# Weighted sums of gathered rows moved to TensorE, all mode evictions to ScalarE, and the selection work placed anew

## The chip, the cores and the metric

One core of a Trainium2 chip runs the whole program in one launch. The metric is the device time of that launch in microseconds (us), lower is better. Engines are named TensorE (PE in the profile, its weight loads PEld), VectorE (DVE), ScalarE (ACT), GpSimd (POOL) and the DMA queue of SyncE (SP). All data are float32.

## What is computed

Input x is 64 images of 64x64 pixels with 3 channels. The reference, cut to what matters:

```python
# tower: Fourier layers on every image
h = layer_norm(x @ fc0_w + fc0_b)                  # 32 channels
for i in range(4):
    x1 = spectral_conv(h, w1[i], w2[i])            # rfft2, 24x12 modes mixed over channels, irfft2
    h = layer_norm(x1 + conv1x1(h)); if i < 3: h = gelu(h)
h = fc3(gelu(fc2(gelu(fc1(h)))))                   # one number a pixel: (64, 64, 64)
# attention over the 64 rows of an image, width 64
h = layernorm(h + attn(h))
# product-key memory, 8 heads
sim = q_pk . keys                                  # per head two lists of 64 scores
s0, i0 = top_k(sim[0], 16); s1, i1 = top_k(sim[1], 16)
scores, at = top_k(s0[:, None] + s1[None, :], 16)  # 16 of 256 pairs
w = softmax(scores); index = i0 + 64 * i1
k = sum_k w[k] * keys_table[index[k]]; v = sum_k w[k] * values_table[index[k]]
h = layernorm(h + softmax(q k^T, causal) v @ Wo)
```

The two tables lie side by side in memory, so one gathered row holds 64 key and 64 value numbers.

## The kernel before, in words

**Tower.** The images go in 8 groups of 8. A group has five stages: four with a step phase and a mode phase, and a last one. A step phase has 25 slots (16 steps and 9 slots in which the pipeline drains); its work is layer norm, the inverse and forward transforms along rows and transposes (lines 275 to 323). The mode phase has five parts in turn, named f3, mix, ts, hi and t3 (PE lines 407, 425, 437, 447 and 459), with 6, 12, 6, 6 and 8 items. Each item fills a PSUM bank: even items one of two "a" banks, which ScalarE empties (`even`, lines 560 to 587), odd items one of two "b" banks, which VectorE empties (`odd`, lines 704 to 723). An item waits until the item two places back in its own pair of banks was emptied. The last stage has 26 slots (fc1, fc2, fc3 and gelu).

**Ffn.** Attention and memory work on tiles of 128 rows (two images), four to a group, 32 in all. A tile goes through PRE (load, small attention, `top16` on sims and candidates, the one-hot "pick" of the 16 indices), then GpSimd gathers 16 rows for each of 8 heads with one indirect DMA each (line 1084, 128 rows of 128 numbers, into one of GB = 2 buffers `gb`), then the weighted sum, then POST (the big attention, residual, norm, store). A gather of a head waits for the sum of the head two places back (`s_ws`), and a tile's first one for its indices (`s_idx`). The weighted sum of a head is 16 ScalarE scalings in place ("scale", line 1194), one VectorE add of halves ("fold", 1338) and three smaller adds ("sum", 1344 and 1348).

**The order.** Every engine runs one instruction stream, tower and Ffn mixed by hand. Each tower slot ends with `slot()`, in which the engine issues the Ffn events that the planner put there. `tile_events` gives each event a time, in tiles, counted from the start of the group in which the tile is handled (a group is four tiles long; a tile's group runs one group behind the tower that makes it). `timetable` turns times into slots by two tables of slot weights: TIME for scale, fold and sum, ROOM for PRE and POST. Of the 178 slots of a group, 100 lie in step phases, 52 in mode phases (13 each) and 26 in the last stage; those of a mode phase come after the items that MODE_SLOTS names. All events of group 7's tiles that don't fit in a tower group go to the tail, in order of time, with no tower beside them. All Ffn matmuls ("jobs", list JOBS, 20 to a tile) use one PSUM bank, `bank(3)`: a job waits on PE until the bank was read after the job before it (line 1096), and since PE is in order, the tower's matmuls wait behind it.

The indices were ready in the plan just before the first sum: PRE of tiles 1 to 3 of a group runs from -0.85 to 0.08, that of tile 0 from -0.15 to 0.08, the scalings from 0.13 on, and POST from 1.0 to 2.2:

```python
start, end = (-0.15, 0.08) if first else (-0.85, 0.08)
...
events.append((0.13 + (u + (p + 1) / PARTS) / HEADS, "scale%d%d" % (u, p)))
events += [(0.15 + (u + 1) / HEADS, "fold%d" % u), (0.16 + (u + 1) / HEADS, "sum%d" % u)]
...
ROOM = slot_ends(1.0, 2.0, 0.2, {"f3": 0.7, "mix": 3.5, "ts": 0.5, "hi": 0.7, "t3": 0.7}, (1.0, 1.5, 2.0))
```

Line 425 multiplies the modes (four tiles of the array, 32 rows by 64 columns); its results go to `m2`, quarter by quarter of the partitions (lines 571 and 715), so that line 437 adds real and imaginary parts by contraction. Line 356 (fc3) puts four products with 32 columns of weights at partitions 0, 32, 64 and 96 of one bank.

Of the kernel before, what the change touches and what calls it, by code (L numbers as in the profile page):

```python
# [30 lines left out]
BANK = 512  # L31
# [51 lines left out]
def build(nc, c, d, hs, kvd, out):  # L83
# [22 lines left out]
    m2 = dk[:, 0:6 * 8 * 48]  # L106
# [8 lines left out]
    def take(n):  # L115
# [5 lines left out]
                                          take(64))  # L121
# [123 lines left out]
    def _(pe):  # L245
# [13 lines left out]
        def stage(kind, g, st, slot):  # L259
# [173 lines left out]
            for n in range(N_TS):  # L433
                out, full = ring(n, A_TS, B_TS)
                for m in range(4):
                    at = n * 384 + m * 96
# [42 lines left out]
    def _(act):  # L479
# [5 lines left out]
        def stage(kind, g, st, slot):  # L485
# [74 lines left out]
            def even(name, total, a0):  # L560
                for n in range(total):
                    if n % 2 == 0:
                        act.wait_ge(s_aF, ab + a0 + n // 2 + 1)
                        yield n, a_bank[(a0 + n // 2) % 2]
# [3 lines left out]
            for n, src in even("f3", N_F3, A_F3):  # L568
                A(f3_dst(xs, n), f3_src(src), ACT.Identity).then_inc(s_aD, 1)
            for n, src in even("mix", N_MIX, A_MIX):  # L570
                for part in range(4):
                    done = A(mix_dst(m2, n, part), mix_src(src, part), ACT.Identity)  # L572
                if n == 0:
# [5 lines left out]
                    done = A(m2[0:32, 0:384].rearrange("p (m z) -> p m z", z=48)[:, :, 0], src[0:32, 0:8],  # L579
                             ACT.Identity, bias=dcs[:, :])  # L580
                done.then_inc(s_aD, 1)
            for n, src in even("ts", N_TS, A_TS):
                A(ts_dst(ss, n), ts_src(src), ACT.Identity).then_inc(s_aD, 1)
            for n, src in even("hi", N_HI, A_HI):
                A(hi_dst(ci, n), hi_src(src), ACT.Identity).then_inc(s_aD, 1)
            for n, src in even("t3", N_T3, A_T3):
                A(gi[0:96, n * BANK:(n + 1) * BANK], src[0:96, :], ACT.Identity).then_inc(s_aD, 1)
# [16 lines left out]
    def _(dve):  # L604
# [9 lines left out]
        def stage(kind, g, st, slot):  # L614
# [89 lines left out]
            def odd(name, total, b0):  # L704
                for n in range(total):
                    if n % 2 == 1:
                        dve.wait_ge(s_bF, bb + b0 + n // 2 + 1)
                        yield n, b_bank[(b0 + n // 2) % 2]
                    if n in MODE_SLOTS[name]:
                        slot()  # L710

            for n, src in odd("f3", N_F3, B_F3):
                V.tensor_copy(f3_dst(xs, n), f3_src(src)).then_inc(s_bD, 1)
# [4 lines left out]
            for n, src in odd("ts", N_TS, B_TS):  # L718
                V.tensor_copy(ts_dst(ss, n), ts_src(src)).then_inc(s_bD, 1)
            for n, src in odd("hi", N_HI, B_HI):  # L720
                V.tensor_copy(hi_dst(ci, n), hi_src(src)).then_inc(s_bD, 1)
            for n, src in odd("t3", N_T3, B_T3):
                V.tensor_copy(gi[0:96, n * BANK:(n + 1) * BANK], src[0:96, :]).then_inc(s_bD, 1)
# [27 lines left out]
def mix_dst(m2, n, part):  # L751
    pair, k12 = n // 4 * 2 + n % 2, n // 2 % 2
    return m2[32 * part:32 * part + 32, pair * 384:(pair + 1) * 384].rearrange("p (m k r) -> p k r m", m=8, k=24)[
# [3 lines left out]
def mix_src(bank, part):  # L757
    half = part % 2
    return bank[32 * part:32 * part + 32, 0:CHUNK_MODES * 32].rearrange(
        "p (k v r m) -> p v k r m", k=CHUNK_MODES, v=2, r=2)[:, half]  # L760
# [663 lines left out]
```

## Time and profile before

| | us |
|---|---|
| median of 3 runs | 6926.85 (6919.14 to 6928.48) |
| the profiled execution, its own time | 6917.17 |
| its span, first to last instruction | 6915.3 |
| TensorE / VectorE / ScalarE / GpSimd busy | 4916.3 / 4543.7 / 3998.5 / 4080.6 |
| mean granted TensorE clock | 0.765 of 2.4 GHz |

A clock of 1.00 in a row is 2.4 GHz and 0.50 is 1.2 GHz. The trace has two matmul records, and two weight loads, for each float32 matmul of the program: 24 matmuls of ts are x48. A busy share is an average over stages with different limits, so the rows below go stage by stage. In rows of windows the columns are: the window, its length, busy time with instruction count in brackets of PE, PEld, DVE, ACT and POOL, the granted clock, the share of the DMA engines and GB/s.

### The profile page before, as it was taken

What the parts mean: (1) busy time and instruction counts of PE and PEld (TensorE: products, weight loads), DVE (VectorE), ACT (ScalarE), POOL (GpSimd) and SP (SyncE); (2) the same over time, 40 slices, a digit from 0 to 9 for tenths busy, and PEclk for the clock granted to TensorE, in tenths of its full rate; (3) what the DMA queues carried; (4) which work ended last, traced back from release to release, by engine and by line L of the source; (5) the groups of instructions that cost most, each with busy time, mean ns of one, the idle gap of its engine ahead of it and who ended that gap; (6) DMA issues with size and microseconds to landing.
All of it is one profiled execution on the core that took longest, in us unless ns stands there. A gap on an engine that the chain in (4) does not pass through costs nothing.

```text
span 6915.3 us, 135962 instructions
## 1 busy us (share of the span) xinstructions
PE 4916.3 (71%) x44522; PEld 3840.7 (56%) x44522; DVE 4543.7 (66%) x14790; ACT 3998.5 (58%) x9660; POOL 4080.6 (59%) x4100
## 2 busy tenths in 40 slices
PE   8887778767786877877787778867788677861111
PEld 7864667366663766456663666546664566721111
DVE  5556777577775767576775777667775767764441
ACT  5554566755675656745666556755667456662322
POOL 0002667656674677746675666745776566757775
PEclk9897877867787878867788778867788677885555
DMA  1000222111221122212221222211221112211111
GB/s 40 22 15 28 58 67 64 46 53 56 62 62 42 56 62 61 58 48 57 60 64 41 58 64 60 58 40 55 61 63 55 51 55 60 62 37 51 52 52 42
DMA packets 182081, 362.74 MB, mean 52 GB/s; under 512 B 88000, under 2 KB 90048, under 8 KB 181184
## 3 DMA queue, kind: packets, MB, share of 16 engines
q0 software_dynamic: 131072, 268.70, 14.1%
q1 hardware_dynamic: 50256, 84.79, 3.9%
q8 instruction: 377, 6.18, 0.4%
q14 instruction: 376, 3.08, 0.2%
HBM read 351.10 MB, written 2.10 MB: 51 GB/s over the span
## 4 chain that ended last, share of the span: by engine, by line
PE 33%; DVE 27%; issue 14%; POOL 14%; ACT 11%; DMA 1%; DVEq 1%; ACTq 0%; SPq 0%; POOLq 0%
POOL ffn L1084 14%; PE psum L437 4%; PE psum L312 3%; DVE dk L716 3%; PE psum L425 3%; DVE ffn L1241 3%; PE psum L344 3%; PE psum L296 2%; PE psum L283 2%; ACT ffn L1194 2%; PE psum L447 2%; PE psum L407 2%; PE psum L284 2%; DVE ffn L1344 2%; DVE ffn L1320 2%
## 5 line engine op out<-in xcount | busy, mean ns | idle before, releaser
L1084 POOL DMA_INDIRECT ffn<-in_kv,ffn x4096 | 4080.4, 996 | 2797.9 <-issue 1860.8
L1194 ACT ACTIVATE ffn<-ffn 128x128 f32<-128x128 f32 x4096 | 1300.0, 393 | 823.3 <-DMA ffn<-in_kv,ffn 819.5
L623 DVE TENSOR_REDUCE ssq<-sq 128x16 f32<-128x512 f32 x640 | 437.3, 683 | 467.9 <-ACT yz L497 405.9
L296 PE MATMUL psum<-cst,yz 128*128 128x128 f32 x2560 | 455.5, 306 | 404.0 <-ACT h L504 231.5
L296 PEld LDWEIGHTS psum<-cst,yz 128*128 128x128 f32 x2560 | 322.3, 156 | 694.7 <-issue 404.6
L283 PEld LDWEIGHTS psum<-wconv,h 128*128 128x128 f32 x4096 | 532.2, 201 | 238.4 <-ACT yz L497 165.8
L283 PE MATMUL psum<-wconv,h 128*128 128x128 f32 x4096 | 591.0, 290 | 77.6 <-ACT yz L497 75.0
L494 ACT ACTIVATE sq<-psum 128x512 f32<-128x512 f32 x640 | 379.2, 592 | 420.6 <-PE psum L284 243.0
L312 PE MATMUL psum<-cst,pl 128*128 128x96 f32 x4096 | 578.3, 290 | 1.0 <-DVE pl L662 0.9
L312 PEld LDWEIGHTS psum<-cst,pl 128*128 128x128 f32 x4096 | 549.1, 209 | 5.3 <-issue 3.3
L425 PE MATMUL psum<-xg,wm 32*64 32x32 f32 x18432 | 487.6, 277 | 82.8 <-DVE dk L716 47.4
L284 PE MATMUL psum<-xg,cst 96*128 96x512 f32 x1024 | 543.6, 613 | 0.0
L425 PEld LDWEIGHTS psum<-xg,wm 32*64 32x64 f32 x18432 | 469.1, 204 | 120.6 <-issue 118.6
L1338 DVE TENSOR_TENSOR ffn<-ffn 128x1024 f32<-128x1024 f32 x256 | 313.1, 1223 | 295.1 <-ACT ffn L1194 285.9
L572 ACT ACTIVATE dk<-psum 32x192 f32<-32x192 f32 x768 | 373.3, 486 | 223.2 <-PE psum L425 198.9
L662 DVE COPY pl<-psum 128x512 f32<-128x512 f32 x512 | 351.1, 686 | 222.1 <-PE psum L312 219.0
L716 DVE COPY dk<-psum 32x192 f32<-32x192 f32 x768 | 366.9, 478 | 158.9 <-PE psum L425 122.7
L654 DVE TENSOR_TENSOR yz<-yz,rs 128x512 f32<-128x512 f32 x640 | 437.0, 683 | 4.0
L504 ACT ACTIVATE h<-psum,lnc 128x512 f32<-128x512 f32 x512 | 397.6, 777 | 70.0 <-PE psum L296 66.5
L497 ACT ACTIVATE yz<-psum 128x512 f32<-128x512 f32 x640 | 378.8, 592 | 0.0
L437 PE MATMUL psum<-cst,dk 128*96 128x64 f32 x1536 | 253.7, 368 | 162.7 <-DVE dk L716 132.3
L1176 ACT ACTIVATE ffn<-psum 128x512 f32<-128x512 f32 (+1 forms) x352 | 166.9, 474 | 340.4 <-PE psum L1130 76.7
(145 smaller groups left out, 8923.0 us busy)
## 6 DMA issues: line engine op xcount, KB each, us to landing
wm<-in_modes SPq DMA_DIRECT2D x192, 384.0 KB
ffn<-in_kv,ffn POOLq DMA_INDIRECT x4096
tower<-pl SPq DMA_DIRECT2D x512, 2.0 KB
h<-in_x SPq DMA_DIRECT2D x64, 48.0 KB
ffn<-in_consts SPq DMA_DIRECT2D x1, 1497.0 KB, 8.8
ffn<-tower SPq DMA_DIRECT2D x32, 32.0 KB
out<-ffn SPq DMA_DIRECT2D x32, 32.0 KB, 2.3
cst<-in_consts SPq DMA_DIRECT2D x1, 818.0 KB, 4.4
```

The source lines that it names most:

```text
L283: mm(y[:, j * P:(j + 1) * P], blk, w, start=(j == 0), stop=False, skip_group_check=True)
L284: last = mm(y, fwi[0:96, (r % 2) * P:(r % 2 + 1) * P], gi[0:96, at:at + BANK], start=False, stop=True, skip_group_check=True)
L296: last = nc.tensor.transpose(t_bank[:, j * P:(j + 1) * P], z[:, j * P:(j + 1) * P], ident)
L312: last = mm(a_bank[at % 2][:, j * 96:(j + 1) * 96], p[:, j * P:(j + 1) * P], fw, start=True, stop=True)
L425: last.append(mm(out, wm[rows, w0:w0 + 64], xs[rows, x0:x0 + 32], start=True, stop=True))
L437: last = mm(out[0:96, m * 64:(m + 1) * 64], m2[:, at:at + 96], cbd2, start=True, stop=True)
L504: A(pixel_run(h, i // 8, i), t_bank.rearrange("p (j x) -> p j x", x=P), fn, scale=lnc[:, 0:1], bias=lnc[:, 1:2]).then_inc(s_h, 1)
L623: V.tensor_reduce(ssq[:, b * 64 + (i % 4) * 16:b * 64 + (i % 4 + 1) * 16], sq[:, (i % 2) * BANK:(i % 2 + 1) * BANK].rearrange("p (a c) -> ...
L654: V.tensor_tensor(z, z, r, ALU.mult).then_inc(s_z, 1)
L716: last = V.tensor_copy(mix_dst(m2, n, part), mix_src(src, part))
L1084: self.nc.gpsimd.indirect_dma_start(out=self.gb[:, at:at + 128], out_offset=None, in_=self.d["kv"], in_offset=bass.IndirectOffsetOnAxis(ap ...
L1194: last = A(row, row, ACT.Identity, scale=self.wt[:, n * TOPK + k:n * TOPK + k + 1])
```

## The change

- The weighted sum of a head becomes 16 matmuls ("sum", a PE job), in four groups of four that lie side by side in 32-column strips of the array, with 128 gathered numbers as the moving side and a block of weights from `wb` as the stationary one, added in PSUM; ScalarE copies the sum to `kv`. VectorE builds each block ("block", 128x512). The 16 scalings, the fold and the adds go.
- For this, indices and weights change their layout once a tile: VectorE spreads them ("spread", "wspread", 128x1024), TensorE turns them ("turn", "wturn", 8 matmuls each with 16 moving columns), and VectorE or ScalarE copies them out. One indirect DMA still fetches 128 rows.
- In the mode phase ScalarE empties all banks; VectorE has only Ffn events there. A mix item is copied in 2 instructions of 128 partitions and not in 4 of 32; the two halves are then added by two matmuls each in ts, 48 where there were 24.
- PRE of all tiles runs from 0.04 to 0.88, the sums from 0.97 to 1.98, POST from 1.9 to 2.97; ROOM has other weights.
- The semaphore waits for the shared bank follow the job before (own signals for turn, wturn, sim and sum).

The diff, cut to its core:

```diff
-    m2 = dk[:, 0:6 * 8 * 48]
+    m2 = [dk[:, k * 768:(k + 1) * 768] for k in range(4)] + [xg[:, 2304 + k * 768:3072 + k * 768] for k in range(2)]
...
-                    last = mm(out[0:96, m * 64:(m + 1) * 64], m2[:, at:at + 96], cbd2, start=True, stop=True)
+                    for half in range(2):
+                        at = half * 384 + m * 96
+                        last = mm(out[0:96, m * 64:(m + 1) * 64], m2[n][:, at:at + 96],
+                                  cbd2[:, half * 64:(half + 1) * 64], start=(half == 0), stop=(half == 1))
...
-            for n, src in even("mix", N_MIX, A_MIX):
-                for part in range(4):
-                    done = A(mix_dst(m2, n, part), mix_src(src, part), ACT.Identity)
+            for n, src, done_sem in ring("mix", N_MIX, A_MIX, B_MIX):
+                for half in range(2):
+                    done = A(mix_dst(m2, n, half), mix_src(src, half), ACT.Identity)
...
-            for n, src in odd("mix", N_MIX, B_MIX):
-                for part in range(4):
-                    last = V.tensor_copy(mix_dst(m2, n, part), mix_src(src, part))
-                last.then_inc(s_bD, 1)
...
+            for name in MODE_SLOTS:
+                for _ in MODE_SLOTS[name]:
+                    slot()
...
-       + ["pick%d%s" % (n, x) for n in range(3) for x in ("eq", "mul", "sum")])
+       + ["pick%d%s" % (n, x) for n in range(3) for x in ("eq", "mul", "sum")] + ["spread", "turn", "wspread", "wturn"])
...
-POST = [("h1Tq", 1.0), ("qT", 1.1), ("kT", 1.35), ("s0", 1.45), ("s1", 1.55), ("expa", 1.83), ("pT0", 1.87),
-        ("o0", 1.9), ("pT1", 1.93), ("o1", 1.96), ("oT", 2.0), ("res2", 2.05), ("ln2", 2.08), ("store", 2.2)]
+POST = [("h1Tq", 1.9), ("qT", 2.0), ("kT", 2.2), ("s0", 2.3), ("s1", 2.4), ("expa", 2.65), ("pT0", 2.69),
+        ("o0", 2.73), ("pT1", 2.77), ("o1", 2.81), ("oT", 2.85), ("res2", 2.88), ("ln2", 2.91), ("store", 2.97)]
...
-    start, end = (-0.15, 0.08) if first else (-0.85, 0.08)
+    start, end = 0.04, 0.88
...
-    events += [(0.02, "expw"), (0.06, "norm")] if first else [(-0.17, "expw"), (-0.12, "norm")]
+    events += [(0.65, "expw"), (0.69, "norm")]
...
+        events += [(0.97 + u / HEADS, "block%d" % u), (0.98 + (u + 1) / HEADS, "sum%d" % u)]
...
-ROOM = slot_ends(1.0, 2.0, 0.2, {"f3": 0.7, "mix": 3.5, "ts": 0.5, "hi": 0.7, "t3": 0.7}, (1.0, 1.5, 2.0))
+ROOM = slot_ends(0.3, 1.5, 0.1, {"f3": 3.0, "mix": 3.0, "ts": 5.0, "hi": 3.0, "t3": 2.5}, (1.0, 1.5, 2.5))
...
+        elif kind[0:3] == "sum":
+            u = int(kind[3])
+            pe.wait_ge(self.s_gath[u % GB], t * (HEADS // GB * 256) + 256 * (u // GB + 1))
+            self.settled(pe)
+            pe.wait_ge(self.s_block, t * HEADS + u + 1)
...
+        elif kind in ("turn", "wturn"):
+            for u in range(HEADS):
+                last = mm(b[:, u * 16:(u + 1) * 16], self.oh[:, u * P:(u + 1) * P], self.eighth, start=True, stop=True)
+        elif kind[0:3] == "sum":
+            u = int(kind[3])
+            for n in range(4):
+                for q in range(4):
+                    at = 4 * q + n
+                    last = mm(b[32 * q:32 * q + 32, 0:P], self.wb[:, (u % 2) * 512 + at * 32:(u % 2) * 512 + at * 32 + 32],
+                              self.gb[:, (u % GB) * 2048 + at * P:(u % GB) * 2048 + (at + 1) * P],
+                              start=(n == 0), stop=(n == 3))
...
-                last = A(row, row, ACT.Identity, scale=self.wt[:, n * TOPK + k:n * TOPK + k + 1])
-            last.then_inc(self.s_u, 1)
...
+            A(dst, b[:, 0:P].rearrange("p (w x) -> p w x", w=2), ACT.Identity).then_inc(self.s_ws, 1)
...
+                dve.wait_ge(self.s_ws, t * HEADS + u - 1 + GB)
...
+            V.tensor_tensor(dst, wt.unsqueeze(3).broadcast_to([P, 4, 4, 32]), place, ALU.mult).then_inc(self.s_block, 1)
```

## Rows read from the trace of the kernel before

**Rows 1.** The page: busy tenths of GpSimd, and the granted clock, in 40 equal slices.

```profile
POOL 0002667656674677746675666745776566757775
PEclk9897877867787878867788778867788677885555
```

**Rows 2.** Windows: group 0 (tower alone), stage 3: steps, modes; then its last stage.

```profile
344.40:407.80 63.40, 60.25 (x441) 50.47 (x439) 41.39 (x97) 37.49 (x71) 0.00 (x0) 1.00 0.06 20
407.80:453.20 45.40, 39.00 (x729) 36.72 (x730) 19.73 (x36) 20.25 (x40) 0.00 (x0) 0.70 0.10 28
453.20:586.30 133.10, 110.55 (x575) 45.29 (x574) 56.38 (x163) 78.45 (x136) 0.00 (x0) 0.94 0.01 4
```

**Rows 3.** Windows of group 4: steps and modes of stages 0 to 3, last stage.

```profile
2971.00:3092.30 121.30, 80.47 (x479) 71.83 (x475) 94.34 (x354) 63.50 (x156) 52.41 (x53) 0.70 0.15 42
3092.30:3153.70 61.40, 43.55 (x742) 40.27 (x742) 48.05 (x226) 31.98 (x81) 41.06 (x43) 0.64 0.24 68
3153.70:3256.30 102.60, 75.56 (x500) 62.28 (x499) 73.95 (x167) 63.26 (x164) 57.28 (x57) 0.87 0.17 49
3256.30:3323.10 66.80, 51.44 (x766) 46.18 (x767) 43.57 (x196) 35.16 (x87) 45.05 (x48) 0.62 0.24 66
3323.10:3416.10 93.00, 73.45 (x487) 60.09 (x485) 79.60 (x220) 63.74 (x161) 64.75 (x59) 0.91 0.20 56
3416.10:3480.50 64.40, 49.41 (x771) 44.80 (x772) 37.33 (x136) 35.12 (x87) 48.30 (x50) 0.68 0.25 71
3480.50:3568.20 87.70, 71.01 (x478) 57.58 (x476) 79.23 (x278) 64.79 (x162) 67.28 (x68) 0.94 0.22 64
3568.20:3619.50 51.30, 43.21 (x750) 41.08 (x750) 33.44 (x63) 32.86 (x81) 36.87 (x36) 0.67 0.25 72
3619.50:3769.40 149.90, 119.48 (x607) 50.40 (x605) 76.87 (x215) 107.94 (x237) 99.99 (x103) 0.90 0.18 49
```

**Rows 4.** Windows: group 1; the tail up to its second gather, its gathers, its end.

```profile
586.30:1371.00 784.70, 596.53 (x5483) 465.59 (x5479) 554.07 (x1825) 484.77 (x1162) 509.71 (x512) 0.79 0.20 57
6186.00:6227.20 41.20, 8.72 (x40) 6.71 (x36) 38.26 (x189) 11.98 (x35) 0.94 (x1) 0.55 0.01 2
6227.20:6878.00 650.80, 96.81 (x343) 74.01 (x343) 236.48 (x966) 192.79 (x622) 495.35 (x511) 0.50 0.19 52
6878.00:6915.30 37.30, 14.26 (x56) 11.77 (x56) 9.20 (x26) 6.85 (x24) 0.80 (x1) 0.50 0.02 5
```

**Rows 5.** Groups by line and form: shapes, count, busy us, mean ns, idle before, its releasers.

```profile
L1194 ACT ACTIVATE ffn<-ffn 128x128 f32<-128x128 f32 x4096 | 1300.0, 393 | 823.3 <-DMA ffn<-in_kv,ffn 819.5
...
L283 PE MATMUL psum<-wconv,h 128*128 128x128 f32 x4096 | 591.0, 290 | 77.6 <-ACT yz L497 75.0
...
L1338 DVE TENSOR_TENSOR ffn<-ffn 128x1024 f32<-128x1024 f32 x256 | 313.1, 1223 | 295.1 <-ACT ffn L1194 285.9 <-DVE ffn L1258 1.1 <-DVE ffn L1239 1.1
...
L1344 DVE TENSOR_TENSOR ffn<-ffn 128x512 f32<-128x512 f32 x256 | 176.9, 691 | 10.6 <-DVE ffn L1241 1.1
...
L587 ACT ACTIVATE xg<-psum 96x512 f32<-96x512 f32 x128 | 72.3, 587 | 43.4 <-PE psum L459 43.4
```

**Rows 6.** Timeline: line 356's four 32-column matmuls, right behind a full-width one of line 1130.

```profile
6185.02 0.11 PEld L356 LDWEIGHTS psum<-z2x,cst 128*32 128x32 f32 x2 [0.33 <-issue]
6185.02 0.62 PE L356 MATMUL psum<-z2x,cst 128*32 128x512 f32 x2
...
6185.49 0.60 PE L356 MATMUL psum<-dk,cst 128*32 128x512 f32 x2
```

**Rows 7.** Windows inside group 0's stage-3 modes: ts, hi, t3.

```profile
432.20:440.60 8.40, 7.92 (x48) 7.75 (x48) 1.26 (x3) 1.14 (x3) 0.00 (x0) 0.50 0.01 2
440.60:449.50 8.90, 7.99 (x24) 6.32 (x24) 2.37 (x3) 2.43 (x3) 0.00 (x0) 0.70 0.00 0
449.50:453.20 3.70, 3.58 (x33) 3.61 (x34) 2.08 (x4) 2.09 (x4) 0.00 (x0) 1.00 0.00 0
```

**Rows 8.** Timeline of the mode phase: an Ffn job, its idle time ahead ended by a ScalarE eviction.

```profile
3439.05 2.04 PE L1125 MATMUL psum<-ffn 64*128 64x128 f32 x8 [1.28 <-ACT ffn L1176]
```

More of the change, by code:

```diff
@@ L806, in dft_constants @@
     cbd = np.kron(np.eye(4), np.eye(WIDTH) - 1.0 / WIDTH)
-    cbd2 = np.kron(np.kron(np.eye(2), np.ones((2, 1))), np.eye(WIDTH) - 1.0 / WIDTH)
+    halves = [np.kron(np.eye(2), np.eye(2)[:, [r]]) for r in range(2)]
+    cbd2 = np.kron(np.concatenate(halves, 1), np.eye(WIDTH) - 1.0 / WIDTH)
     pad = lambda m, n: np.concatenate([m, np.zeros((P - m.shape[0], n))], 0) if m.shape[0] < P else m
@@ L884, in tile_events @@
 def tile_events(tile):
-    first = tile % TILES == 0
-    start, end = (-0.15, 0.08) if first else (-0.85, 0.08)
+    start, end = 0.04, 0.88
     events = [(start - 0.03, "hin")]
     events += [(start + (end - start) * n / len(PRE), kind) for n, kind in enumerate(PRE)]
-    events += [(0.02, "expw"), (0.06, "norm")] if first else [(-0.17, "expw"), (-0.12, "norm")]
+    events += [(0.65, "expw"), (0.69, "norm")]
     for u in range(HEADS):
-        for p in range(PARTS):
-            events.append((0.13 + (u + (p + 1) / PARTS) / HEADS, "scale%d%d" % (u, p)))
-        events += [(0.15 + (u + 1) / HEADS, "fold%d" % u), (0.16 + (u + 1) / HEADS, "sum%d" % u)]
+        events += [(0.97 + u / HEADS, "block%d" % u), (0.98 + (u + 1) / HEADS, "sum%d" % u)]
     events += [(at, kind) for kind, at in POST]
@@ L922, in timetable @@
     for at, kind, tile in EVENTS:
-        sums = kind[0:4] in ("fold", "scal") or kind[0:3] == "sum"
+        sums = kind[0:4] in SUMS
         g, part = divmod(at, TILES * UNIT)
@@ L939, with own_signal @@
 TABLE = timetable()
+def own_signal(kind):
+    return kind in ("turn", "wturn", "sim0", "sim1") or kind[0:3] == "sum"
 def slot_order(g):
-    slots, jobs, count = [[] for _ in range(SLOTS)], 0, 0
+    slots, jobs, reads, count = [[] for _ in range(SLOTS)], 0, 0, 0
+    before = None
     for s, at, kind, tile in TABLE:
+        if kind in JOBS:
+            free, before = before, (kind, tile)
         if s // SLOTS == g:
-            slots[s % SLOTS].append((kind, tile - TILES * g, jobs))
-            jobs += kind in JOBS
+            off = tile - TILES * g
+            if kind in JOBS:
+                back = None if free is None else (free[0], free[1] - TILES * g)
+                slots[s % SLOTS].append((kind, off, jobs, reads, back))
+                jobs += 1
+                reads += not own_signal(kind)
+            else:
+                slots[s % SLOTS].append((kind, off, None, None, None))
             count += links(kind)
-    return slots, jobs, count
+    return slots, jobs, reads, count
 ORDER_0, ORDER_1, ORDER_G, ORDER_T = slot_order(0), slot_order(1), slot_order(2), slot_order(GROUPS)
```

194 lines of the change are left out of this document (103 added, 91 removed).

## The prediction

> **What bounds the kernel now.** I read the page's slices first, then windows cut at the phases, then groups by line. The slices [rows 1] show three regimes: in the first three slices GpSimd does nothing (the tower alone), then seven groups repeat, and in the last four GpSimd stays at 7 tenths or so while the clock has fallen to half. No share of busy time names a bound, so the phases are taken one by one.
>
> The tower alone [rows 2] takes 63.4 us for a step phase, with PE busy 60.25 at full clock; 45.4 us for a mode phase, with PE at 39.0; 133.1 for the last stage. PE bounds all three. With the Ffn beside it [rows 3] the same phases take 404.6 us (four step phases: 121.3, 102.6, 93.0, 87.7), 243.9 (four mode phases) and 149.9, together 798.4. In the step phases PE is busy 300.5 of 404.6, VectorE 327.1 and ScalarE 255.3; VectorE, at 90% in the last of the four, is the nearest to a bound, and the wait for gathers adds to it (ScalarE's scalings waited 819.5 us for gathers over the run [rows 5]). In the tail GpSimd is the bound: 512 gathers in 650.8 us [rows 4], 1.27 us each with the issue gap, 20.3 us a head, while ScalarE and VectorE mostly wait.
>
> The whole is 586.3 us up to the end of group 0 [rows 2], 784.7 for group 1 [rows 4], about 800 for each of groups 2 to 7, of which group 4 in rows 3 stands for all, and 729.3 for the tail [rows 4]. The profiled execution took 6917.2 us, 1.9 of it outside the span; the median of the runs is 9.7 higher (0.14%). A measurement here can tell about 0.2% from no change.
>
> **The planner, worked.** With the new times and ROOM weights I put every PE job of a group in its slot. Before there were 80: 44 in step phases, 21 in mode phases, 15 in the last stage. Now there are 120: 45 in step phases, 16 of them sums; 59 in mode phases, 10 of them sums; 16 in the last stage, 6 of them sums. So PE's extra jobs go where PE has its lowest clock. Group 1 has 91 where it had 67, since tiles come later by 0.8 of a tile; what it lacks lands in the tail.
>
> **Unloaded engines.** Of a group's 32 heads, ScalarE loses 512 scalings, 162 us at 0.317 each (1300.0 over 4096) [rows 5], and gains 32 sum copies, about 12. VectorE loses the fold (39 us), the 512-wide adds (22) and the smaller ones, and gains 32 blocks of the shape 128x512, 22 us at 0.691 each [rows 5], and 8 spreads of 128x1024, 10 us at 1.223. It also loses half the mode evictions, 79 us at 19.73 a stage [rows 2], which ScalarE takes. Neither stays near a bound in the step phases.
>
> **Step phases.** Base 4 x 63.4 = 253.6 [rows 2]. Sums: line 356 is the nearest thing, four 32-column products side by side. Its eight records (two to a product) lie in two rounds 0.47 us apart [rows 6] for 512 columns, so the four strips run together, and a round of 128 columns is about 0.12. A sum has eight such rounds, plus 0.33 of idle time at the change from a full-width matmul to a 32-column one [rows 6]: 1.3 us at full clock, 2.1 at half. The lower bound is half of that; the upper bound is no overlap at all, 32 records of about 0.144 (line 283's busy time over its count [rows 5]), 4.6 us. I take 1.3, as the shapes are closest to line 356. So: 16 sums, 20.8; 29 other jobs at 1.2 us, 34.8 (before it was 59.5 us of PE for 44 jobs at a lower clock [rows 2, 3]); 12 us for handoffs, 0.4 each.
>
> The Trainium skill (TensorEngine Tiling, Key Properties) says that a change of tiling mode drains the array, which speaks against this change, since each sum is two such changes. By that rule, the trace agrees: the 0.33 us of rows 6 stand at such a change. Without it a sum would be 1.0 us and a group 10 us shorter.
>
> A further wait is new. PE now waits for a whole head's 16 gathers, where ScalarE waited for four. For tile 1 of a group "turn" falls in step slot 20 and "sum0" in slot 22 of the same phase, two slots or some 6 us later, but a gather takes 20.3 [rows 4]; PE, with the tower's steps behind it, waits 14 us. For tile 2 the same pair is in f3's second and mix's third slot, and costs 6. Bounds: 0 and 20 each. Step phases: 253.6 + 20.8 + 34.8 + 12 + 14 = 335, 69 less than 404.6.
>
> **Mode phases.** Base 4 x 45.4 = 181.6. Then:
> - ts doubled: 24 matmuls more, 7.9 us at the half clock that holds there [rows 7]. But the clock comes back some 13.7 us after ts begins (the 0.70 of hi means 5.3 of its 8.9 us at half clock [rows 7]); with ts 16 us long, its last 2 us and all of hi would be at full clock, which gives some 3.3 back. I take 4.6, bounds 0 and 7.9; four times, 18.
> - t3 is evicted by ScalarE alone, 8 x 0.587 = 4.7 [rows 5] against PE's 3.6 [rows 7]: 1.1, four times, 4.4. The other parts stay under PE: both engines together spend 40 us on a mode phase's evictions [rows 2], half the mix copies go, and so f3, mix, ts and hi cost ScalarE some 24 us where they cost PE 35. A mix copy of 128 partitions is taken to cost what one of 32 does, as both move 192 numbers a partition, so two do the work of four.
> - 10 sums at 2.1, 21. 49 other jobs at 1.5 us, 73.5: the 21 jobs before raised PE's busy time from 156.0 to 187.6 [rows 2, 3].
> - 21 jobs share a slot with the one before and must wait for its eviction: 1.0 us each, 21, between nothing, where the eviction is done in time, and the 1.28 of idle time ahead of a job of today [rows 8].
> - In three slots h1T stands right behind the layer norm of its tile, a VectorE chain of about 4 us, which PE now waits for: 10.5. The gather wait: 6.
>
> Together 336, 92 more than 243.9. What is queued behind each of these waits is the mode ring itself, as PE has nothing else to issue. VectorE, with some 30 us of Ffn work in each mode phase and nothing else, gets ahead here, and its late evictions, part of the 56 us that PE idles in the mode phases of rows 3, go; the base of rows 2 has 26 us of idle time and none of them.
>
> **Last stage.** 16 jobs for 15, 6 of them sums, less ScalarE work beside gelu (108 us busy, 79 in the tower alone [rows 2, 3]): no change, bounds -6 and +10. It is covered by the 22 us that PE idles there in rows 2.
>
> **Tail.** At the end of group 7 tile 3's indices are five slots old, about one head. Seven heads of it remain, 7 x 20.3 = 142 us, then 32 heads as before. The 41.2 us before the first gathers [rows 4] go, since tile 28's selection (some 72 us) hides under those seven heads. 101 more. The end of 37.3 us stays: four scalings, a fold and the adds behind the last gather go (some 4 us by rows 5), and the sum, its copy and the qT job that now comes behind it take about the same. Say 100, bounds 80 and 110.
>
> **The sum.** A group: -69 + 92 + 0 = +23.5. Seven groups +164.5. Group 1 has 29 jobs fewer than a later one, not 13: -30. Group 0, ts and t3: +23. Tail: +100. In all +258, and 6917.2 + 258 = 7175.
>
> **Rivals.**
> - *Mode phases absorb the jobs* (faster). With VectorE free, the jobs fill PE's idle time, and handoffs, the layer-norm waits and both gather waits vanish: -51.5 a group, so -28 a group in all, 6917 - 196 + 93 = 6814. For it: rows 3 show a stage of 51.3 us with three jobs, only 6 above the base. Against: 9 or 10 jobs made stage 2 19 us longer, and now it gets 16, and stage 3 gets 21. It decides from -13 a group, where groups and tail cancel. Chance 0.33.
> - *Step phases don't fall as far* (slower still). PE's clock stays near the 0.70 of the first phase in rows 3 because of the gather wait and the sums: 35 us more a group, 7420. Chance 0.10.
> - *The sums do not overlap*: 4.6 us and not 1.3 to 2.1, some 90 a group, 7800. The change then doesn't do what it is for. Chance 0.05.
> - *A wash*: group gain and tail cancel, within 0.2% of 6917. Chance 0.04.
>
> My forecast, slower by PE's mode phases and the later tail, has 0.48. Slower in all 0.63, same 0.04, faster 0.33. The range reaches to the first two rivals, 6810 to 7440; the bounds of the terms (half the jobs' handoffs, ts at 7.9, a sum at half its price) lie inside it.
>
> **What would show it.** Right: step phases near 84 us with VectorE near 55; stage 3's mode phase the longest, near 100, with PE over 80% and the clock at 0.5 to 0.6; PE waits for a gather of over 10 us before sum0 of tile 1; a tail of about 830. Wrong: mode phases under 70 us, sums over 3 us, a clock in ts and mix near 1.0, or a tail near 730.

## The result, and the profile after

The changed kernel takes 7064.59 us, median of 4 runs (7057.14 to 7072.96), against 6924.70 for the kernel before (4 runs, 6919.14 to 6928.48): a ratio of 1.0203, 95% interval 1.0185 to 1.0221. It is 140 us slower. The forecast was 7175, slower, in a range of 6810 to 7440. The profiled execution took 7071.65, its span 7069.8 (before 6915.3), so 154.5 more by the spans.

The page's slices, as in rows 1. GpSimd has four empty slices at the start where there were three, and it now ends with five at 7 tenths or so where there were four; the clock at half covers the same last slices, five where it was four.

```profile
POOL 0000656675666655665666655576566655677775
PEclk9888877887787877888788777978778877855555
```

Windows of group 0 (tower alone), to be laid beside rows 2 and 7: stage 3's steps, its modes, the last stage, then mix, ts, hi and t3 inside those modes. The columns are those of rows 2.

```profile
367.60:431.00 63.40, 60.28 (x441) 50.48 (x439) 40.70 (x96) 38.31 (x73) 0.00 (x0) 1.00 0.06 20
431.00:483.30 52.30, 46.62 (x778) 44.30 (x779) 0.00 (x0) 24.25 (x52) 0.00 (x0) 0.67 0.08 25
483.30:595.30 112.00, 98.58 (x545) 38.52 (x543) 48.05 (x103) 76.70 (x131) 0.00 (x0) 1.00 0.01 4
...
437.60:454.90 17.30, 14.13 (x576) 13.67 (x576) 0.00 (x0) 8.89 (x26) 0.00 (x0) 0.61 0.24 72
...
454.90:471.00 16.10, 15.59 (x96) 15.43 (x96) 0.00 (x0) 2.28 (x6) 0.00 (x0) 0.50 0.00 1
471.00:479.60 8.60, 7.64 (x24) 6.06 (x24) 0.00 (x0) 4.85 (x6) 0.00 (x0) 0.73 0.00 0
479.60:483.30 3.70, 3.67 (x34) 3.70 (x35) 0.00 (x0) 3.02 (x7) 0.00 (x0) 1.00 0.02 4
```

The steps are unchanged. The mode phase grew by 6.9; ts alone grew by 7.7 (8.4 before, [rows 7]); VectorE does nothing in it and ScalarE, alone, is busy for 24.25, less than half. The last stage is 21 us shorter, since a tile's selection no longer stands in it.

Windows of group 4, answering to rows 3: steps and modes of stages 0 to 3, then the last stage, then the whole group.

```profile
2967.50:3056.30 88.80, 78.66 (x610) 70.09 (x601) 53.16 (x163) 42.75 (x84) 66.15 (x69) 0.79 0.23 69
3056.30:3117.60 61.30, 55.82 (x878) 51.90 (x878) 37.02 (x196) 30.51 (x74) 38.92 (x39) 0.69 0.22 64
3117.60:3211.50 93.90, 84.14 (x639) 69.55 (x639) 51.49 (x122) 42.81 (x85) 69.72 (x70) 0.87 0.21 62
3211.50:3281.60 70.10, 63.65 (x915) 57.11 (x916) 35.10 (x245) 27.84 (x60) 38.60 (x42) 0.66 0.20 57
3281.60:3387.10 105.50, 82.04 (x638) 69.34 (x636) 61.41 (x131) 47.19 (x101) 53.94 (x54) 0.84 0.15 46
3387.10:3466.90 79.80, 69.80 (x898) 62.21 (x899) 20.13 (x143) 28.60 (x63) 46.85 (x50) 0.59 0.20 57
3466.90:3549.30 82.40, 72.44 (x613) 59.71 (x612) 65.36 (x211) 45.87 (x97) 55.94 (x56) 0.94 0.20 60
3549.30:3640.40 91.10, 71.11 (x952) 64.12 (x945) 21.64 (x96) 30.17 (x67) 52.60 (x55) 0.66 0.19 54
3640.40:3776.50 136.10, 118.88 (x792) 53.48 (x794) 91.49 (x311) 86.46 (x160) 84.10 (x84) 0.96 0.16 44
...
2967.50:3776.50 809.00, 696.55 (x6918) 557.50 (x6913) 436.81 (x1612) 382.19 (x784) 506.82 (x514) 0.80 0.19 56
```

Added up, with rows 3 and the forecast beside them (all us of group 4):

| us | before | forecast | after |
|---|---|---|---|
| four step phases | 404.6 | 335 | 370.6 |
| four mode phases | 243.9 | 336 | 302.3 |
| last stage | 149.9 | 150 | 136.1 |
| group | 798.4 | 822 | 809.0 |

One cut in these windows matters. Stage 0's mode phase ends here with the last matmul of t3 (3117.6), but two Ffn jobs that stand in that slot run until 3124.9, with 2.97 us of waiting between them, and so fall into the next window. Counted to their slot, as the forecast counts jobs, the step phases are 362.5 and the mode phases 311.0; the kernel before has no job at that cut.

VectorE is near no bound any more (65.4 of 82.4 in the busiest step phase), and neither is ScalarE. PE is: 696.6 of 809.0.

Windows of group 1 and of the tail (whole, then up to the end of the last gather, then the rest), answering to rows 4.

```profile
595.30:1352.90 757.60, 654.78 (x6499) 522.42 (x6499) 419.18 (x1560) 368.15 (x732) 389.63 (x395) 0.80 0.17 49
...
6209.80:7069.80 860.00, 247.03 (x1951) 196.16 (x1941) 245.23 (x1177) 64.84 (x213) 620.07 (x631) 0.50 0.17 49
...
6209.80:7032.60 822.80, 228.79 (x1855) 181.10 (x1845) 238.67 (x1155) 58.39 (x191) 620.07 (x631) 0.50 0.18 51
7032.60:7069.80 37.20, 18.24 (x96) 15.06 (x96) 6.56 (x22) 6.45 (x22) 0.00 (x0) 0.50 0.01 3
```

The whole, by these windows and rows 2 and 4: group 0 +9.0, group 1 -27.1, groups 2 to 7 together +41.9 (4856.9 from 1352.9 to 6209.8, against 4815.0), tail +130.7 (860.0 against 729.3). That is 154.5. **Five sixths of the loss is the tail.**

What PE waited for in group 4: engine, line, what released it, then us in total, times, and the longest.

```profile
PE psum L1184 <- DMA ffn<-in_kv,ffn: 21.5, 2, 13.3
PE psum L283 <- ACT yz L499: 8.8, 7, 3.2
PE psum L1144 <- DVE ffn L1260: 7.7, 4, 3.5
PE psum L1178 <- DVE ffn L1400: 7.1, 3, 3.3
```

The first line is the wait for a whole head's gathers that the forecast put at 14 and 6: 13.3 in stage 2's steps and 8.2 in stage 3's modes. In the timeline the sum after it stands alone with PE idle for 13.32 us while GpSimd gathers, and it is slow because the clock fell meanwhile (granted 0.50 over this sum); two other sums of the same group, in stage 0's steps, show its cost at full clock (granted 1.00 over both).

```profile
3024.45 1.03 PE L312 MATMUL psum<-cst,pl 128*128 128x96 f32 x8
3025.41 1.08 PE L1184 MATMUL psum<-ffn 128*32 128x128 f32 x32
...
3049.92 1.03 PE L312 MATMUL psum<-cst,pl 128*128 128x96 f32 x8
3051.06 1.08 PE L1184 MATMUL psum<-ffn 128*32 128x128 f32 x32
...
3377.26 1.93 PE L1184 MATMUL psum<-ffn 128*32 128x128 f32 x32 [13.32 <-DMA ffn<-in_kv,ffn]
```

Groups by line and form (columns as in rows 5): the sums, the blocks, the mix copies.

```profile
L1184 PE MATMUL psum<-ffn 128*32 128x128 f32 x8192 | 374.2, 340 | 765.0 <-DMA ffn<-in_kv,ffn 648.6 <-issue 36.8 <-ACT ffn L1211 34.2
...
L577 ACT ACTIVATE dk<-psum 128x192 f32<-128x192 f32 x512 | 191.7, 510 | 279.7 <-PE psum L425 267.5 <-issue 12.2
L1387 DVE TENSOR_TENSOR ffn<-ffn 128x512 f32<-128x512 f32 x256 | 175.9, 689 | 207.9 <-ACT ffn L1227 162.9 <-ACT ffn L1221 9.2 <-DVE ffn L1327 7.5
```

A sum costs 374.2 over 256, 1.46 us in the mean. That is 0.046 a record, where line 283's full-width ones take 0.144 [rows 5], so the four strips overlap. The blocks cost what a 128x512 add did.

### The profile page after: what moved, and what is told of

The parts are those of the page before. It is cut to its first block, busy times and chain, and to the rows that moved or that the text cites. A ratio compares the mean times of both kernels' runs of the same rounds, so it can differ in the third digit from the quotient of the medians.

```text
span 7069.8 us, 153028 instructions
## 1 busy us (share of the span) xinstructions
PE 5620.8 (80%) x55274; PEld 4495.7 (64%) x55274; DVE 3502.3 (50%) x12902; ACT 3055.9 (43%) x6268; POOL 4036.1 (57%) x4100
## 4 chain that ended last, share of the span: by engine, by line
PE 63%; POOL 12%; issue 10%; ACT 8%; DVE 7%; DMA 1%; DVEq 0%; ACTq 0%; POOLq 0%; SPq 0%
POOL ffn L1097 12%; PE psum L438 7%; PE psum L425 6%; PE psum L283 6%; PE psum L312 6%; PE psum L284 5%; PE psum L296 4%; PE psum L1184 4%; PE psum L344 3%; PE psum L449 3%; PE psum L303 3%; PE psum L275 3%; PE psum L407 2%; PE psum L336 2%; PE psum L323 1%
## 5 line engine op out<-in xcount | busy, mean ns | idle before, releaser
L1097 POOL DMA_INDIRECT ffn<-in_kv,ffn x4096 | 4035.9, 985 | 2996.2 <-issue 2012.3
L1184 PE MATMUL psum<-ffn 128*32 128x128 f32 x8192 | 374.2, 340 | 765.0 <-DMA ffn<-in_kv,ffn 648.6
L1184 PEld LDWEIGHTS psum<-ffn 128*32 128x32 f32 x8192 | 287.8, 135 | 856.6 <-issue 851.8
L1227 ACT ACTIVATE ffn<-psum 128x128 f32<-128x128 f32 x256 | 71.4, 279 | 1009.2 <-PE psum L1184 1007.0
L296 PE MATMUL psum<-cst,yz 128*128 128x128 f32 x2560 | 428.7, 293 | 33.5 <-DVE yz L659 14.9
L1271 DVE MAX8 ffn<-ffn 128x8 f32<-128x64 f32 (+1 forms) x1536 | 205.5, 206 | 315.7 <-ACT ffn L1209 272.6
L438 PE MATMUL psum<-cst,dk 128*96 128x64 f32 x2048 | 335.8, 368 | 30.4 <-ACT xg L577 30.4
L438 PEld LDWEIGHTS psum<-cst,dk 128*96 128x96 f32 x2048 | 330.1, 279 | 36.3 <-ACT xg L577 32.7
```

Source lines behind the costliest of these rows:

```text
L296: last = nc.tensor.transpose(t_bank[:, j * P:(j + 1) * P], z[:, j * P:(j + 1) * P], ident)
L438: last = mm(out[0:96, m * 64:(m + 1) * 64], m2[n][:, at:at + 96], cbd2[:, half * 64:(half + 1) * 64], start=(half == 0), stop=(half == 1))
L1097: self.nc.gpsimd.indirect_dma_start(out=self.gb[:, at:at + 128], out_offset=None, in_=self.d["kv"], in_offset=bass.IndirectOffsetOnAxis(ap ...
L1184: last = mm(b[32 * q:32 * q + 32, 0:P], self.wb[:, (u % 2) * 512 + at * 32:(u % 2) * 512 + at * 32 + 32], self.gb[:, (u % GB) * 2048 + at ...
```

## The experiments

Ratios are to the kernel before on the same chip (medians 6920.74, 6925.82 and 6919.99 on the three chips). Diffs of the first five kernels and of late_stagger are against the changed kernel; the others say against which.

### The mode phase as before (undo_modes)

```diff
-            for n, src, done_sem in ring("mix", N_MIX, A_MIX, B_MIX):
-                for half in range(2):
-                    done = A(mix_dst(m2, n, half), mix_src(src, half), ACT.Identity)
+            for n, src in even("mix", N_MIX, A_MIX):
+                for part in range(4):
+                    done = A(mix_dst(m2, n, part), mix_src(src, part), ACT.Identity)
...
+            for n, src in odd("mix", N_MIX, B_MIX):
+                for part in range(4):
+                    last = V.tensor_copy(mix_dst(m2, n, part), mix_src(src, part))
```

f3, ts, hi and t3 likewise, and ts is 24 matmuls again.

> The changed kernel with the mode phase of before: both engines empty the banks, mix copies in four parts, 24 matmuls in ts. Theory A (TensorE bounds the mode phases, and doubling ts costs 7.7 us in each of 32): the ts phase falls from 16.2 to 8.5 us, VectorE's late copies give a part back in the stages with much selection, in all 6850 to 6920 us. Rival B (VectorE had to be free of evictions for the mode phases to hold the new jobs): stages 2 and 3 grow by more than ts gives, 7060 us or more.

Measured: 7129.24, ratio 1.0300 (1.0279 to 1.0321), so 65 us slower than with the changed mode phase. Theory A missed and rival B came. In group 0 its mode phase is as before, some 7 us a stage shorter. In group 4, with the Ffn beside it, PE waits for VectorE's odd banks. Two lines of PE's waits in group 4 (columns as before):

```profile
PE psum L437 <- DVE dk L716: 11.7, 3, 6.7
...
PE psum L459 <- DVE dk L721: 6.1, 4, 2.5
```

The window of stage 0's mix in group 4 shows VectorE; it has 29.90 us of work in 32.80:

```profile
3058.20:3091.00 32.80, 18.48 (x617) 17.18 (x616) 29.90 (x177) 12.83 (x28) 23.02 (x25) 0.57 0.32 88
```

So the part that makes the tower alone slower (ts twice as long) makes the loaded groups faster: VectorE's copies no longer queue behind selection work. This run undoes three things at once (the engine, the packing and the doubled ts); the next one takes them apart. A stage's mix is 31.1 us in groups 2 to 6 of the changed kernel and 38.5 here. The Trainium skill (TensorEngine Tiling, PSUM Bottleneck) advises to empty PSUM with both ScalarE and VectorE. By that rule this kernel should be the faster one; the trace agrees only while VectorE has nothing else, in group 0, and the 65 us go against it once VectorE has a queue of its own.

### One engine, but packed as before (ts_single)

```diff
-                for half in range(2):
-                    done = A(mix_dst(m2, n, half), mix_src(src, half), ACT.Identity)
+                for part in range(4):
+                    done = A(mix_dst(m2, n, part), mix_src(src, part), ACT.Identity)
...
-                    for half in range(2):
-                        at = half * 384 + m * 96
-                        last = mm(out[0:96, m * 64:(m + 1) * 64], m2[n][:, at:at + 96],
-                                  cbd2[:, half * 64:(half + 1) * 64], start=(half == 0), stop=(half == 1))
+                    at = n * 384 + m * 96
+                    last = mm(out[0:96, m * 64:(m + 1) * 64], m2[:, at:at + 96], cbd2, start=True, stop=True)
```

> The changed kernel with ScalarE alone in the mode phase, but mix copies in four parts of 32 partitions and 24 matmuls in ts. Theory A (ts is a plain addition to TensorE's time, ScalarE has room): ts 8.5 us in place of 16.2, mix up by 1 to 3 us, 6870 to 6940 us. Rival C (the ring becomes bound by ScalarE, whose mix copies double from 9 to 18 us a stage): mix in group 0 above 23 us where it was 17.4, 7000 us or more.

Measured: 7105.19, ratio 1.0258 (1.0241 to 1.0275), about 40 us slower than with the doubled ts (a difference of 0.0055 between the ratios). Theory A missed and rival C came, with mix in group 0 at 26.0. The window is mix in group 0's stage 3, to be read beside the 17.30 of the changed kernel:

```profile
441.50:467.50 26.00, 14.14 (x576) 13.64 (x576) 0.00 (x0) 23.53 (x50) 0.00 (x0) 0.57 0.16 48
```

ScalarE, with 48 copies of 32 partitions, is busy for 23.53 and PE waits for it. Copies of 128 partitions win 8.7 us in mix and the second half of ts costs 7.7. The doubled ts is the price at which one engine can keep up.

This kernel and undo_modes differ only in the engines that empty the banks. In group 0 two engines are faster: undo_modes has this mix in 18.30 us.

```profile
416.70:435.00 18.30, 14.16 (x576) 13.70 (x576) 11.48 (x24) 12.01 (x26) 0.00 (x0) 0.61 0.24 68
```

Over the whole run they are slower, 7129.24 against 7105.19, and the intervals of the two ratios don't touch. So about 24 of undo_modes' 65 us come from giving VectorE half of the banks again, and about 40 from giving up the wide copies with their doubled ts.

### Selection, sums and attention placed as before (undo_place)

```diff
-    start, end = 0.04, 0.88
+    first = tile % TILES == 0
+    start, end = (-0.15, 0.08) if first else (-0.85, 0.08)
...
-        events += [(0.97 + u / HEADS, "block%d" % u), (0.98 + (u + 1) / HEADS, "sum%d" % u)]
+        events += [(0.15 + u / HEADS, "block%d" % u), (0.16 + (u + 1) / HEADS, "sum%d" % u)]
```

POST, ROOM, expw and norm as before too.

> The changed kernel with the times and slot weights of before (selection from -0.85 or -0.15 to 0.08, sums from 0.15 on, old POST). Theory A: the tail goes back from 858 to some 730 us, group 0's last stage gets its 20 us back, mode phases lose jobs that step phases gain at full clock, group period within 15 us of 809: 6920 to 7040 us. Rival B (the new placement is what shortened the step phases): period 830 or more, 7100 us or more.

Measured: 6935.62, ratio 1.0025 (1.0006 to 1.0044). Theory A held. Almost the whole loss is gone: the tail is 738.2 us and not 860. Up to the tail nothing is gained: it starts at 6212.3 in this trace and at 6209.8 in that of the changed kernel, since groups 2 to 6 are shorter (802.0 in the mean against 809.0) and groups 0 and 1 longer. The window is stage 0's steps of group 4 and the line is PE's longest wait there: the first tile's indices are turned late, and PE stands for 16.5 us before the turn.

```profile
3010.40:3133.30 122.90, 89.01 (x639) 79.31 (x635) 86.82 (x326) 44.63 (x88) 54.84 (x56) 0.71 0.16 43
```

```profile
PE psum L1179 <- DVE ffn L1371: 18.1, 2, 16.5
```

### Scalings and adds in place of the sums (undo_sums), and each part alone

In undo_sums the 16 scalings, fold and adds are back, at times that fit the new placement:

```diff
-        events += [(0.97 + u / HEADS, "block%d" % u), (0.98 + (u + 1) / HEADS, "sum%d" % u)]
+            events.append((0.93 + (u + (p + 1) / PARTS) / HEADS, "scale%d%d" % (u, p)))
+        events += [(0.95 + (u + 1) / HEADS, "fold%d" % u), (0.96 + (u + 1) / HEADS, "sum%d" % u)]
```

> Weighted sums by ScalarE and VectorE as before, with the new placement (sums moved by 0.8 of a tile with it) and ScalarE alone in the mode phase. Theory A (TensorE is the bound, so 1.5 us of it for each of 256 sums and 48 us for turning cost more than the freed engines give): 6950 to 7060 us, not slower than the changed kernel. Rival B (freeing ScalarE of 512 scalings a group is what pays): step phases back near 100 us, mode phases near 95, 7200 us or more.

Measured: 7189.48, ratio 1.0383 (1.0366 to 1.0400). The sums on TensorE are worth some 125 us in this placement (129 by the medians over the kernel before). Theory A missed; rival B was near, with 98 us for a step phase, but a mode phase came to 75 in the mean, and not 95.

only_sums is the kernel before with the sums, only_modes with the new mode phase, only_place with the new times (each the same edits as above, applied to the kernel before).

> The kernel before with the sums on TensorE alone: old mode phase on two engines, old times. From the runs so far: undoing the mode part of the changed kernel cost 65 us, and the old placement with the other two parts gave 6936. If the parts simply add: 6990 to 7010 us. If VectorE, freed of folds and adds, carries its mode copies in time (there are fewer selection steps in the mode phases of the old placement), ts at 8.5 us decides: 6800 to 6900 us.

> The kernel before with the mode phase on ScalarE alone and ts doubled, sums and times as before. If the parts add (undoing the sums cost the changed kernel 125 us): 7040 to 7080 us, since ScalarE has 162 us of scalings a group beside the copies. If ScalarE was idle enough: 6900 to 6960 us.

> The kernel before with the new times and slot weights alone (scale, fold and sum moved by 0.8 of a tile with them). If the parts add (the placement cost the other two parts 129 us, 122 of them in the tail): 7040 to 7070 us. If the placement needs the freed VectorE of the mode part (VectorE's copies late behind the selection that now lies in the mode phases): the period over 850 us and 7250 us or more.

All three came out between the two ranges that were expected of them (6972.84, 6995.26 and 7199.52).

Medians less that of the kernel before on the same chip, and, from the one profiled execution of each, the lengths of a group (mean of 2 to 6) and of the tail:

| sums | modes | placement | us | ratio, interval | group | tail |
|---|---|---|---|---|---|---|
| | | | 0 | | 802.1 | 729 |
| x | | | +47 | 1.0054 (1.0033, 1.0074) | 813.9 | 739 |
| | x | | +69 | 1.0104 (1.0087, 1.0121) | 808.9 | 731 |
| | | x | +274 | 1.0401 (1.0381, 1.0422) | 831.5 | 852 |
| x | x | | +15 | 1.0025 (1.0006, 1.0044) | 802.0 | 738 |
| x | | x | +209 | 1.0300 (1.0279, 1.0321) | 822.7 | 857 |
| | x | x | +269 | 1.0383 (1.0366, 1.0400) | 825.5 | 852 |
| x | x | x | +140 | 1.0203 (1.0185, 1.0221) | 809.0 | 860 |

No part is a gain on its own. Sums and modes pay for each other: together they cost 15, apart 47 (37 by the ratio) and 69. The placement costs 125 on top of both, nearly all of it what it adds to the tail (860 less 738), and 274 alone.

### The sums later (late_sums)

The gather wait is one of placement: the sum comes before its head's rows can be there. All blocks and sums 0.07 of a tile later:

```diff
-        events += [(0.97 + u / HEADS, "block%d" % u), (0.98 + (u + 1) / HEADS, "sum%d" % u)]
+        events += [(1.04 + u / HEADS, "block%d" % u), (1.05 + (u + 1) / HEADS, "sum%d" % u)]
```

> The changed kernel with blocks and sums 0.07 of a tile later, nothing else. Theory A (TensorE's two waits for a tile's first gather, 21.5 us a group, are on the path, since the tower stands behind them): both go, the period falls by 12 to 20 us in seven groups, 6930 to 6980 us; the tail stays, as GpSimd bounds it from the same start. Rival (the waits only move: other sums wait, or the steps take the time for something else): 7040 to 7080 us.

Measured: 6855.86, ratio 0.9894 (0.9878 to 0.9911), **209 us faster than the changed kernel and 1.1% faster than the kernel before**. The theory had the direction right and about half of the size (6930 to 6980). The row is group 4 whole, to be read beside the 809.00 of the changed kernel; of the two lines of PE's waits in it the first is now the largest in total that an Ffn job has, and the second is what is left of the gather wait.

```profile
2886.90:3661.90 775.00, 681.57 (x6912) 543.13 (x6908) 437.05 (x1612) 381.04 (x784) 510.79 (x515) 0.82 0.22 59
```

```profile
PE psum L1184 <- ACT ffn L1211: 7.3, 7, 1.6
...
PE psum L1184 <- DMA ffn<-in_kv,ffn: 1.8, 3, 1.1
```

Of the 34.0 us that this group is shorter, 19.0 are idle time of PE (93.4 against 112.4) and 15.0 are busy time of the same matmuls, at a granted clock of 0.82 and not 0.80. The wait seems to cost nearly as much again in clock as in time (seems, since the shift also moved jobs between phases, and the clock could not be held). In the trace the sum behind the 13.32 of idle time takes 1.93 against 1.08.

### Controls: is it lateness, or the gather wait?

before_late: the kernel before, with scalings, folds and adds 0.07 later.

```diff
-            events.append((0.13 + (u + (p + 1) / PARTS) / HEADS, "scale%d%d" % (u, p)))
+            events.append((0.20 + (u + (p + 1) / PARTS) / HEADS, "scale%d%d" % (u, p)))
```

> The kernel before with scale, fold and sum 0.07 of a tile later, nothing else. If what the later sums gave the changed kernel (209 us) is a matter of the whole-head wait that came with TensorE's sums, little changes here, since the scalings wait a quarter of a head at a time and ScalarE has slack: 6880 to 6940 us. Rival: the plan of before had the same fault, ScalarE's 50 us of gather waits a group hold the tower too, and the period falls by 10 us or more: 6860 us or less.

Measured: 6918.19, ratio 0.9994 (0.9984 to 1.0004), no change, as expected. So the gain of late_sums belongs to kernels in which PE waits for the gathers, not to late consumers as such.

old_late: undo_place with blocks and sums 0.08 later. old_late_first: that, and the first tile's selection to 0.16 and not 0.08, its expw and norm 0.06 later with it.

```diff
-        events += [(0.15 + u / HEADS, "block%d" % u), (0.16 + (u + 1) / HEADS, "sum%d" % u)]
+        events += [(0.23 + u / HEADS, "block%d" % u), (0.24 + (u + 1) / HEADS, "sum%d" % u)]
...
-    start, end = (-0.15, 0.08) if first else (-0.85, 0.08)
+    start, end = (-0.15, 0.16) if first else (-0.85, 0.08)
```

> Sums on TensorE, modes on ScalarE, the placement of before with blocks and sums 0.08 of a tile later. If the two findings add (old placement -129, later sums somewhat less than -209, as this version has no wait for a gather among its longest): 6780 to 6880 us. If in this placement TensorE's waits are those for the turning alone (16.5 us in one place of a group, the first tile's indices): 6900 us or more.

> The same, with the selection of a group's first tile spread over 0.31 of a tile and not 0.23 (to 0.16, not 0.08). If TensorE's wait of 16.5 us for the spread of that tile is on the path: 10 to 20 us a group less than old_late, 70 to 140 in all, less some 15 us in the tail. Rival: its gathers then start too late for its first sum, and the wait comes back there: within 30 us of old_late.

Measured: 6978.42, ratio 1.0076 (1.0058 to 1.0094), and 7050.81, ratio 1.0189 (1.0161 to 1.0217). The gain hoped for from old_late did not come, but the other case of its expectation did (6900 or more); of old_late_first both the theory and its rival missed, as it is 72 us slower than old_late. The groups are 809 and 818 us, with stage 0's steps at 135 and 148 us where undo_place has 123: the wait for the first tile's turn stays (15.7 the longest) or gives way to two shorter ones, before the turn (8.0) and before a sum that waits until VectorE has read the last job's result out of the shared bank (9.2), and more Ffn work stands in those 25 slots. Why later sums lengthen that phase even where its longest wait stays was not isolated. A short tail and sums late enough to find their rows were not had together in this way.

late_stagger tries that by another way, from late_sums: the k-th tile of a group 0.08 k earlier (expw and norm too), with its sums spread over 0.92 of a tile.

```diff
-    start, end = 0.04, 0.88
+    shift = 0.08 * (tile % TILES)
+    start, end = 0.04 - shift, 0.88 - shift
...
-        events += [(0.97 + u / HEADS, "block%d" % u), (0.98 + (u + 1) / HEADS, "sum%d" % u)]
+        events += [(1.04 - shift + 0.92 * u / HEADS, "block%d" % u), (1.05 - shift + 0.92 * (u + 1) / HEADS, "sum%d" % u)]
```

> late_sums with each tile's selection and sums 0.08 of a tile earlier than that of the tile before it, and the sums of a tile over 0.92 of a tile: two more heads are done when the tower ends. Theory (the tail is 20.6 us a head by GpSimd): the tail falls from 861 to some 822 us, 6810 to 6830 us in all. Rival (22.3 us a head is too near to the 20.6 of a gather, TensorE waits in the groups): 6860 us or more.

Measured: 6948.49, ratio 1.0034 (1.0018 to 1.0051). The rival's time and its wait came: PE waits for gathers again. Whether the closer sums or the shift of the tiles brought it back was not taken apart. PE's waits in group 4, and the tail's window (without its last 2.6 us; the whole tail is 847.5):

```profile
PE psum L1185 <- DMA ffn<-in_kv,ffn: 25.5, 4, 11.6
```

```profile
6098.60:6943.50 844.90, 245.27 (x1889) 195.17 (x1885) 243.93 (x1175) 64.29 (x211) 594.09 (x605) 0.50 0.18 48
```

The gather wait is back, in four places, with a group of 794 us against 777.5 (means of groups 2 to 6), and the tail fell by only 16 (from 863.1 in late_sums).

## Why the prediction was right, and where it was wrong

The sign and its two reasons held: PE's mode phases grew and the tail came later. The forecast was 110 us too high, the sum of several terms that were mis-sized on both sides. That step and mode phases missed by nearly the same amount in opposite ways is luck, and the range, which ran from one rival to the other, is 630 us wide; that the time lies in it says little beside what the phases say.

Of the signs that were named: the wait of over 10 us for a gather came (13.3). Stage 3's mode phase is the longest, but at 91.1 us, with PE at 78% and a clock of 0.66. The step phases are 93 us in the mean and not 84, with VectorE at 58; the tail is 860 and not 830. Of the signs of being wrong, one is half there: stage 0's mode phase is under 70 us (61.3, or 68.5 with the jobs of its last slot).

- **Step phases: 335 forecast, 370.6 measured** (362.5 by the slots). Of the 69 us that this step promised, 34 came (42 by the slots). PE's busy time in them came to 317.3 where the step's own terms make 297 (241 of the tower, 20.8 and 34.8): it priced the jobs and the tower at full clock, and the windows show 0.79, 0.87, 0.84 and 0.94. Idle time came to 53.3 against 38.6 (12.6 of the tower alone, 12, and 14). The size is that of the rival "step phases don't fall as far" (35), but its condition, a clock near 0.70, was not met. late_sums shows what the gather wait has to do with it: with the wait gone the four phases take 339 us (mean of groups 2 to 6), where the forecast's terms without the 14 make 321. So the wait seems to have cost 31 us there and not 14, about half of the miss. The other 18 (13 by the slots) no run takes apart.
- **Mode phases: 336 forecast, 302.3 measured**, with stage 3's the longest at 91.1, as said. Busy time was 260.4 where the terms make 269. The rest is idle: 41.9, where the terms make 67. By what ended it, 19.2 of it are handoffs, short waits of an Ffn job for the bank to be read after the job before, none over 1.5 us; the forecast's 21 held. The layer-norm waits are 5.7 where it had 10.5, the gather wait 8.2 where it had 6. The tower's own matmuls wait for only 8.7, where the base brought in 25.6 [rows 2]: the mis-sized term is the base's idle time, which the jobs fill and the forecast kept beside them. The longest layer-norm wait and one of the two longest handoffs, both in stage 3's window:

```profile
PE psum L1144 <- DVE ffn L1260: 3.5, 1, 3.5
PE psum L1134 <- ACT ffn L1211: 1.5, 1, 1.5
```

- **ts: +4.6 a stage forecast, +7.7 measured**, the upper bound nearly. The clock did not come back earlier: it stayed at 0.50 through all 16.10 us of ts and was 0.73 over hi, so it rose about as far into hi as in rows 7. The step failed in taking the return as a time after ts began.
- **t3: +1.1 forecast, 0 measured** (3.70 both times; ScalarE 3.02 busy).
- **Sum: 1.3 us at full clock, 2.1 at half**, measured 1.08 and 1.93. The price held but for the 0.33 of idle time at the change to 32-column strips. Rows 6 were misread there: the 0.33 stands on the row of the weight load (PEld), and the matmul row beside it has no idle time. Nor does it show here: of the two sums at full clock above, one starts 0.11 after the matmuls before it end and the other not at all. The Trainium skill (TensorEngine Tiling, Key Properties) has a drain at such a change. By that rule there is one at every sum; in these rows it is no more than 0.11 us of idle time.
- **Gather wait: 14 and 6 forecast, 13.3 and 8.2 measured.** But it was priced as idle time alone. In late_sums 15.0 us of PE's busy time in group 4 go with it, at a higher clock.
- **Last stage: 0 forecast, -13.8 measured**, beyond the lower bound of -6. PE's busy time is as it was (118.9 and 119.5); its idle time fell from 30.4 to 17.2, with ScalarE busy for 86.5 and not 107.9. The step left out the new placement, which is what shortened it. The lighter ScalarE is not the reason: only_place has the scalings still on ScalarE, at the new times, and its last stage in group 4 is 132.0 us, with ScalarE busy for 107.75 of them, while undo_place has the lighter ScalarE at the times of before, and its last stage idles as long as ever:

```profile
3654.40:3809.00 154.60, 123.86 (x768) 54.69 (x766) 67.54 (x218) 87.70 (x163) 93.67 (x97) 0.90 0.18 45
```

- **Group 0: +23 forecast, +9.0 measured.** An oversight: the first tile's selection stood in its last stage [rows 2, 133 us], and the new times take it out (112.0). The ts term, in the mode phases, came as +6.9 four times.
- **Group 1: -6.5 forecast (-30 and +23.5), -27.1 measured.**
- **Tail: +100 forecast, +130.7 measured**, beyond the bound of 110. The mechanism held: heads back to back, and 37.2 us at the end as before. Two sizes were off: 631 gathers, 39.4 heads, where 39 were counted, and 822.8 us over them, 20.9 a head and not 20.3. Over 39 heads the 0.6 is 23 us. The kernels with the new times and the old scalings (undo_sums, only_place) have a tail of 852, with 639 gathers, 39.9 heads, at 20.4 a head. So the late placement accounts for 123 of the 130.7 us, and TensorE's sums for some 8. With these sums GpSimd pauses six times in the tail for 2.1 us between two gathers, which it never does in those two kernels; why was not isolated.

In all, measured less forecast: group 0 -14, group 1 -21, groups 2 to 7 -99, tail +31, together -103 against the forecast of +258 by the spans (+154.5).

The rival with the chance of 0.33, "mode phases absorb the jobs", takes 37.5 us off the mode phases and so lets them grow by 54 where the forecast had 92; they grew by 58 (67 by the slots). Its length is near, its mechanism half right: the jobs did fill PE's idle time, but handoffs, layer-norm and gather waits stayed. late_sums removes the gather waits alone of these (in the mode phases of its group 4 the handoffs are 20.7 us and the layer-norm waits 4.8), and it is faster than the kernel before by 1.1%.

## What to carry to other kernels

Before moving a consumer of gathered rows to the engine that carries the main work, work out where its first event falls behind the producer: an engine in order turns one early sum into a stop of everything behind it, and here, it seems, also into lost clock; a shift of 0.07 of a tile was worth 3%. Price a later pipeline in the tail first, by what is left to do there at its bottleneck's rate: here seven heads were left over, at 20.9 us each. And test parts of a change together as well as alone, since two that cost 47 and 69 us apart cost 15 together.

## What the runs showed of the hardware that was not expected

- A ScalarE copy from PSUM of 128 partitions by 192 numbers lasted 510 ns, but copies behind one another overlapped, and each occupied the engine for 191.7 / 512 = 0.374 us. Of the 32-partition copies of the same 192 numbers (ts_single), 48 and the phase's two others kept it busy for 23.53 us, at most 0.49 each. So a wider copy in a row of them cost less of the engine's time, and not more.
- With twice the matmuls in ts, the granted clock stayed at 0.50 for all 16.10 us, with PE busy for 15.59 of them, and came back only within hi (0.73), as it had behind 8.40 us of ts (0.70 in hi, [rows 7]).
- Four groups of four matmuls in 32-column strips (32 records) took 1.08 us together, 0.034 a record, where 8 full-width ones of line 312 took 1.03.
